# A context attention loop over pairs of heads, with all engine loops written out

## The chip, the cores and the metric

The kernel runs on one core of a Trainium2 chip. The metric is the device time of one execution in microseconds. The core's engines (TensorE, VectorE, ScalarE, GpSimd, and SyncE, which here only issues DMAs) each run their own list of instructions in order and meet through semaphores.

## What is computed

Two transformer layers over x (4, 256, 256), with a context of (4, 64, 256). The change lies in the attention of the second layer over the context and the sequence itself, and, by its loops, in the attention that opens that layer's ffn.

```python
x = x + L0_xattn(_layernorm(x), ctx, ctx)
x = x + L0_ffn(_layernorm(x), ...)
x = x + L1_xattn(_layernorm(x), ctx, ...)     # the stage that is changed
x = x + L1_ffn(_layernorm(x), ...)            # attention (16 heads of 128), then 4 experts, top 2

# L1_xattn: 16 query heads, 4 key/value heads, head size 128, L=256 rows, T=64 context keys
q = rms_norm((x @ wq).reshape(B, L, 16, 128), q_norm_w)
k = rms_norm((x @ wk).reshape(B, L, 4, 128), k_norm_w)
k_ctx = rms_norm((h_ctx_kv @ wk_ctx).reshape(B, T, 4, 128), k_norm_w)
q = q * cos + rotate_half(q) * sin
k = k * cos + rotate_half(k) * sin
k_full, v_full = concat([k_ctx, k]), concat([v_ctx, v])     # 64 + 256 keys, causal on the 256
scores = einsum(q, k_full) / sqrt(128) + mask
out = einsum(softmax(scores), v_full).reshape(B, L, 2048) @ wo
```

## The kernel before

Every matrix product is done in fp16 with each operand split into a high and a low half, as three passes (high by high and the two mixed ones). So nearly each value that comes out of PSUM is copied to its high half by ScalarE (the steps called `..._hi`) and subtracted from it into the low half by VectorE (`..._lo`).

The stage `layer1_ctx_attention` runs 16 turns, one for each pair of batch and key head (n); each has four slots, one for each query head (j). For a turn TensorE projects three blocks of keys (64 context rows and 256 own rows) and of values (`kv_project`, L841), four queries (`q_project`, L866), turns keys and queries (`k_turn` L859, `q_turn` L880), multiplies them (`score`, L889, with a bf16 matmul of the identity and a causal matrix, L901, ahead of each half, so that the mask is in PSUM already), turns the probabilities (`prob_turn`, L910), multiplies by the values (`attend`, L923) and projects the output (`out_project`, L937). The scores of one head are 128 rows by 512 columns, in two halves: columns 0 to 192 (the first 128 rows) and 192 to 512 (the others).

ScalarE squares the keys with a sum over each row (`k_squares`, L992), and the queries (`q_squares`, L1018, two operations a head), copies high halves, and takes exponentials from PSUM with a sum over the row (`exponent`, L1035, two operations a head). `prob_norm` (L1045) scales the first half of the probabilities. `prob_hi` (L1052) copies the turned probabilities, `piece_hi` (L1058) the high half of a piece of the next stage's weights, `group_out` (L1074) the sum of a turn's output. VectorE applies the rotary tables (`k_rows` L1138, `q_rope` L1158), takes the row maxima with two reduces (`row_max`, L1174, and the product for `exp_bias`, L1182), then `row_inv` (L1184): a reciprocal, and at L1192 the scaling of the second half. GpSimd raises the sums of squares to the power -1/2 (`k_inv` L1268, `q_inv` L1274), adds the two halves of the rotation (`k_sum` L1281, `rope_sum` L1287), adds a turn's output to x (`residual`, L1293) and splits the low half of a weight piece (`split_piece`, L1300). SyncE loads the four pieces of the next stage's weights of a turn (L827 to L836) into four buffers. All four count on one semaphore, and the four loads of a turn begin when all four pieces of the turn before have been split.

The order on each engine is written by hand in its `slots`. Nothing reorders it. Turn 0 and turn 15 stand outside the loop, and turns 1 to 14 are a hardware loop on each engine (`Fori`), so that addresses and the counts of the waits come from registers there.

The next stage (`layer1_attention`, from L1352) is built likewise: 16 turns of four heads, with `Fori` on all engines; its `row_max` already adds the mask with `tensor_tensor_reduce` (L1668), and GpSimd fills the mask at L1808 to L1811 at the stage's start.

## Time and profile before

| | |
|---|---|
| three runs | 828.64, 828.77, 827.91 us, median 828.64 |
| profiled execution | 828.12 us; its span 826.0 us |
| granted clock, mean over the span | 0.938 of full speed |
| TensorE busy | 710.7 us (86%), 6965 matmuls |
| VectorE busy | 665.5 us (81%), 1891 instructions |
| ScalarE busy | 575.9 us (70%), 1719 |
| GpSimd busy | 536.0 us (65%), 672 |
| DMA | 23.53 MB, mean 28 GB/s |
| context attention | about 65 to 426 us |
| attention of the ffn | about 427 to 756 us |

The shares are means over all stages. A busy time of TensorE is an upper bound, because the ends of its matmuls are modelled. The span runs from the first to the last recorded instruction. The table does not tell who waits for whom; for this the profile has a chain of waits, groups by line, and a timeline for each engine.

### The profile page before, as it was taken

The numbers are of one execution on the slowest core, as the hardware profiler recorded it, in microseconds if no ns is written. First come the engines' busy times: TensorE is split into PE (matmuls) and PEld (weight loads), VectorE is DVE, ScalarE is ACT, GpSimd is POOL, SyncE is SP. The second block draws the span as 40 slices with busy tenths as digits, with TensorE's granted clock in tenths as the row PEclk, the third lists the DMA queues.
The fourth block names the chain that finished last, engine by engine and source line by source line (L and its number), as shares of the span: only waits on it lengthen the run. The fifth ranks groups of instructions, "written<-read, shape, count | busy, mean of one in ns | idle before, by whom it ended". The sixth has DMA issues, their size and how long they took to land. (4 is left out here: it accounts for less than half of the span.)

```text
span 826.0 us, 25060 instructions
## 1 busy us (share of the span) xinstructions
PE 710.7 (86%) x6965; PEld 580.1 (70%) x6965; DVE 665.5 (81%) x1891; ACT 575.9 (70%) x1719; POOL 536.0 (65%) x672
## 2 busy tenths in 40 slices
PE   3545899999999999999846999999999999984787
PEld 2424677777777777777734788888888888873455
DVE  5987788888888888888868788888888888876687
ACT  6942688877777777887743777777777777773623
POOL 2662566666666776676664777778877777773223
PEclk9655999999999999999987999999999999996889
DMA  9301000000000000000013000000000000000000
GB/s 317 107 0 33 2 27 26 25 25 25 25 25 25 25 25 25 25 25 25 26 27 89 8 8 6 6 6 8 11 6 6 6 6 6 6 8 25 1 26 27
DMA packets 32430, 23.53 MB, mean 28 GB/s; under 512 B 6801, under 2 KB 30481, under 8 KB 31889
## 3 DMA queue, kind: packets, MB, share of 16 engines
q1 hardware_dynamic: 32400, 23.17, 9.5%
q8 instruction: 15, 0.25, 0.1%
q14 instruction: 15, 0.11, 0.0%
HBM read 22.11 MB, written 1.05 MB: 28 GB/s over the span
## 5 line engine op out<-in xcount | busy, mean ns | idle before, releaser
L1773 POOL TENSOR_TENSOR rope_a<-rope_a,rope_b 128x512 f32<-128x512 f32 x64 | 81.4, 1272 | 43.1 <-DVE rope_b L1651 43.0
L1427 PE MATMUL ps<-w_fqkv,hT 128*128 (+1 forms) x768 | 97.1, 276 | 1.5 <-DVE hT L247 1.5
L1766 POOL TENSOR_TENSOR rope_a<-qk_raw,tab_cos 128x512 f32<-128x512 f32 x64 | 82.3, 1285 | 24.7 <-DVE qk_raw L1635 24.2
L1041 ACT ACTIVATE prob<-ps,exp_bias,small 128x192 f32<-128x192 f32 (+1 forms) x128 | 71.2, 560 | 19.8 <-DVE exp_bias L1182 18.1
L1427 PEld LDWEIGHTS ps<-w_fqkv,hT 128*128 (+1 forms) x768 | 72.6, 99 | 12.1 <-DVE hT L247 1.9
L1291 POOL TENSOR_TENSOR rope_b<-rope_b 128x256 f32<-128x256 f32 x64 | 46.7, 729 | 50.0 <-DVE rope_b L1166 50.0
L1563 ACT ACTIVATE prob<-prob,neg_max 128x128 f32<-128x128 f32 (+1 forms) x128 | 57.4, 449 | 24.8 <-DVE neg_max L1668 22.9
L932 PE MATMUL ps<-probT,vpair 128*128 128x128 f16 (+1 forms) x768 | 64.0, 233 | 11.7 <-DVE probT L1199 10.3
L932 PEld LDWEIGHTS ps<-probT,vpair 128*128 (+1 forms) x768 | 52.7, 98 | 20.2 <-DVE probT L1199 17.9
L905 PE MATMUL ps<-kT,qkT 128*128 (+2 forms) x576 | 63.2, 238 | 0.0
L1556 ACT ACTIVATE qkT<-ps 128x512 f16<-128x512 f32 x64 | 38.3, 598 | 30.6 <-PE ps L1454 30.6
L945 PE MATMUL ps<-w_xo,oT 128*128 (+1 forms) x384 | 53.4, 274 | 2.0 <-DVE oT L1205 0.9
L874 PE MATMUL ps<-w_xq_moe,hT 128*128 (+1 forms) x768 | 55.1, 221 | 0.0
L1502 PE MATMUL ps<-w_fo,oT 128*128 (+1 forms) x384 | 53.7, 277 | 1.1 <-DVE oT L1688 1.1
L1440 PE MATMUL ps<-w_fqkv,hT 128*128 (+1 forms) x384 | 53.7, 277 | 0.0
L1682 DVE TENSOR_TENSOR probT<-ps,probT 128x384 f16<-128x384 f32 x64 | 35.4, 553 | 21.6 <-ACT probT L1579 21.6
L1572 ACT ACTIVATE prob<-prob,inv_sum 128x128 f32<-128x128 f32 (+1 forms) x128 | 51.4, 449 | 0.8 <-DVE inv_sum L1677 0.8
L874 PEld LDWEIGHTS ps<-w_xq_moe,hT 128*128 (+1 forms) x768 | 48.8, 99 | 1.4
L1635 DVE SCALAR_TENSOR_TENSOR qk_raw<-w_xkv,ps 128x512 f32<-128x512 f32 x64 | 43.7, 682 | 7.2 <-issue 5.1
L1178 DVE TENSOR_REDUCE neg_max<-ps 128x1 f32<-128x192 f32 (+1 forms) x128 | 47.9, 416 | 1.8 <-PE ps L905 0.6
L1279 POOL TENSOR_TENSOR small<-small,neg_half 128x2 f32<-128x2 f32 x64 | 45.3, 708 | 5.0
L1049 ACT ACTIVATE prob<-prob,inv_sum 128x192 f32<-128x192 f32 x64 | 29.1, 455 | 26.5 <-DVE inv_sum L1189 26.3
(233 smaller groups left out, 2193.0 us busy)
## 6 DMA issues: line engine op xcount, KB each, us to landing
w_fo<-in_L_xattn_wq SPq DMA_DIRECT2D x2, 1024.0 KB, 10.1
w_fo<-in_L_xattn_wo SPq DMA_DIRECT2D x2, 1024.0 KB, 5.3
piece<-in_L_ffn_wq SPq DMA_DIRECT2D x16, 128.0 KB, 2.1
piece<-in_L_ffn_wk SPq DMA_DIRECT2D x16, 128.0 KB, 2.2
piece<-in_L_ffn_wv SPq DMA_DIRECT2D x16, 128.0 KB, 2.3
piece<-in_L_ffn_wo SPq DMA_DIRECT2D x16, 128.0 KB, 2.3
piece<-in_L_ffn_we SPq DMA_DIRECT2D x32, 64.0 KB, 1.8
x<-in_x SPq DMA_DIRECT2D x2, 512.0 KB, 6.5
```

The source lines that it names most:

```text
L874: last = nc.tensor.matmul(q_rows[j % 2][:, P * t:P * t + P], hT[:, a, c, bass.ds(b * S + t * P, P)], m.w_xq[:, w, c, bass.ds(h * HD, HD)], ...
L905: last = nc.tensor.matmul(bank(2, at, at + width), m.qkT[:, j % 2, a, P * t:P * t + P], m.kT[:, n % 2, w, k0:k0 + width], start=False, sto ...
L932: last = nc.tensor.matmul(ps_o[:, o0:o0 + w_], m.vpair[:, n % 2, a, t], m.probT[:, j % 2, w, p0:p0 + w_], start=(t == 2 and i == 0), stop= ...
L945: last = nc.tensor.matmul(bank(5, 256 * t, 256 * t + 256), m.oT[:, j % 2, a, P * t:P * t + P], m.w_xo[:, w, h], start=(j == 0 and i == 0 a ...
L1041: nc.scalar.activation(m.prob[:, j % 2, a0:a1], bank(2, a0, a1), ACT.Exp, bias=m.exp_bias[:, j % 2, t:t + 1], scale=rq[:, j, t:t + 1], acc ...
L1427: last = nc.tensor.matmul(bank(j % 2, 256 * t, 256 * t + 256), hT[:, a, c, bass.ds(b * S + t * P, P)], m.w_fqkv[:, w, c, 0:2, bass.ds(h * ...
L1440: last = nc.tensor.matmul(bank(2, 256 * t, 256 * t + 256), hT[:, a, c, bass.ds(b * S + t * P, P)], m.w_fqkv[:, w, c, 2, bass.ds(h * HD, 2 ...
L1502: last = nc.tensor.matmul(bank(6, 256 * t, 256 * t + 256), m.oT[:, j % 2, a, P * t:P * t + P], m.w_fo[:, w, h], start=(j == 0 and i == 0 a ...
L1563: nc.scalar.activation(m.prob[:, j % 2, a0:a1], m.prob[:, j % 2, a0:a1], ACT.Exp, scale=-1.0, bias=m.neg_max[:, j % 2, t:t + 1], accum_out ...
L1572: nc.scalar.activation(m.prob[:, j % 2, a0:a1], m.prob[:, j % 2, a0:a1], ACT.Copy, scale=m.inv_sum[:, j % 2, t:t + 1]).then_inc(s["norm"], 1)
L1766: nc.gpsimd.tensor_tensor(m.rope_a[:, j % 2], qk_raw[j % 2], m.tab_cos[:].rearrange("p t k d -> p t (k d)"), ALU.mult).then_inc(s["ra"], 1)
L1773: nc.gpsimd.tensor_tensor(m.rope_a[:, j % 2], m.rope_a[:, j % 2], m.rope_b[:, j % 2], ALU.add).then_inc(s["rope"], 1)
```

## The change

In the context stage the work on queries is done for two heads at once: `q_project` takes matmuls of 256 columns (and is asked for in halves t), `q_turn`, `q_hi`, `q_lo`, `q_rope`, `rope_sum` are 512 wide. `q_squares` is one operation of 512 columns without a sum; a new step on VectorE, `q_sum`, adds up the squares for both heads, and `q_inv` has four columns. The causal matmuls go; the two blocks of own keys are laid out so that each half of the scores is one matmul a pass (`kT` becomes 448 columns, `k_turn` has four transposes), and `row_max` becomes a fill of one column and two `tensor_tensor_reduce` of scores plus mask, which write the sum into `prob`. `exponent` works on `prob` in place, and `prob_norm` scales both halves, so `row_inv` is the reciprocal alone. `attend` and `out_project` stand one slot later, with `out_hi` and `out_lo`. `piece_hi` stands ahead of `prob_hi`, `group_out` in slot 2, `residual` in slot 3. Each of the four pieces has a semaphore of its own and is loaded when its own buffer is free. The mask is filled in this stage, not in the next. The rotary tables are written for two heads (10 operations for 7). The two bf16 copies of L571 and L572 go.

In both attention stages, `Fori` on every engine becomes a Python `for`, so that each turn's instructions are written out with constants.

The diff, cut: runs of more than two removed lines are left out (the old functions stand above), and so are the same edits of the loops in the next stage; lines are moved left.

```diff
 def load(n):
...
+    for i, k in enumerate(("wq", "wk", "wv", "wo")):
+        done(sp, s["wlo"], 4 * n + i - 3)
+        if i < 3:
+            sp.dma_start(m.piece[:, i].rearrange("p (c d) -> p c d", c=C),
+                         wf[k][:, :, bass.ds(n * HD, HD)]).then_inc(s[f"load{i}"], 16)
+        else:
+            sp.dma_start(m.piece[:, 3], wf_o[:, n]).then_inc(s[f"load{i}"], 16)
 load(0)
-with sp.Fori(1, N) as n:
-    sp.wait_ge(s["wlo"], 4 * n)
+for n in range(1, N):
     load(n)
...
 def k_turn(n):
     pe.wait_ge(s["krope"], n + 1)
     pe.wait_ge(s["vlo"], 3 * n + 3)
-    for t in range(3):
-        last = nc.tensor.transpose(bank(6, P * t, P * t + P), k_a[:, t], m.ident)
+    for t, at in ((0, 128), (1, 64), (1, 256), (2, 384)):
+        last = nc.tensor.transpose(bank(6, at, at + P), k_a[:, t], m.ident)
     last.then_inc(s["kT"], 1)
...
+def q_project(n, jp, t):
+    b, h = n // G, (n % G) * G + 2 * jp
+    kp = 2 * n + jp
+    if t == 0:
+        done(pe, s["ra"], kp - 1)
+        done(pe, s["rb"], kp - 1)
+    for c in range(C):
+        for i, (a, w) in enumerate(PASSES):
+            last = nc.tensor.matmul(q_rows[jp][:, 256 * t:256 * t + 256],
+                                    hT[:, a, c, bass.ds(b * S + t * P, P)],
+                                    m.w_xq[:, w, c, bass.ds(h * HD, 2 * HD)],
+                                    start=(c == 0 and i == 0), stop=(c == C - 1 and i == 2))
+    if t == 1:
+        last.then_inc(s["q"], 1)
+def q_turn(n, jp):
+    kp = 2 * n + jp
+    pe.wait_ge(s["rope"], kp + 1)
+    done(pe, s["qhi"], kp)
+    done(pe, s["qlo"], kp)
+    for hp in range(2):
+        for t in range(2):
+            at = 256 * hp + P * t
+            last = nc.tensor.transpose(bank(1, at, at + P), qa[jp][:, 2 * t + hp], m.ident)
     last.then_inc(s["qT"], 1)
 def score(n, j):
     k = 4 * n + j
-    pe.wait_ge(s["qlo"], k + 1)
-    pe.wait_ge(s["qhi"], k + 1)
+    if j % 2 == 0:
+        pe.wait_ge(s["qlo"], 2 * n + j // 2 + 1)
+        pe.wait_ge(s["qhi"], 2 * n + j // 2 + 1)
     if j == 0:
         pe.wait_ge(s["klo"], n + 1)
         pe.wait_ge(s["khi"], n + 1)
-    done(pe, s["exp"], 2 * k)
     done(pe, s["max"], 2 * k)
...
+    for t, (a0, a1) in enumerate(halves_of_scores):
+        q0 = 256 * (j % 2) + P * t
         for i, (a, w) in enumerate(PASSES):
...
+            last = nc.tensor.matmul(bank(2, a0, a1), m.qkT[:, j // 2, a, q0:q0 + P],
+                                    m.kT[:, n % 2, w, P * t:P * t + a1 - a0], start=(i == 0), stop=(i == 2),
+                                    skip_group_check=True)
     last.then_inc(s["score"], 1)
 def prob_turn(n, j):
     k = 4 * n + j
-    pe.wait_ge(s["norm0"], k + 1)
-    pe.wait_ge(s["norm1"], k + 1)
+    pe.wait_ge(s["norm"], 2 * k + 2)
     done(pe, s["phi"], k)
     done(pe, s["plo"], k)
     pr = m.prob[:, j % 2]
-
     for at, src in ((0, 0), (128, 256), (256, 384), (384, 128)):
         last = nc.tensor.transpose(ps_pT[:, at:at + P], pr[:, src:src + P], m.ident)
...
+def slots(n, first, left):
     for j in range(4):
-        if not (last and j == 3):
+        if j < 3 or left >= 1:
             score(n + (j + 1) // 4, (j + 1) % 4)
         prob_turn(n, j)
-        if j == 0 and not last:
+        if j == 0 and left >= 1:
             kv_project(n + 1, 0)
-        if not (last and j >= 2):
-            q_turn(n + (j + 2) // 4, (j + 2) % 4)
+        if j == 0:
+            q_turn(n, 1)
+        if j == 2 and left >= 1:
+            q_turn(n + 1, 0)
+        if j == 1 and left >= 1:
+            kv_project(n + 1, 1)
+        if j == 2 and left >= 1:
+            k_turn(n + 1)
+        if j < 3 and left >= 1:
+            q_project(n + 1, int(j > 0), int(j != 1))
+        if j == 3 and left >= 2:
+            q_project(n + 2, 0, 0)
         if not (first and j == 0):
...
+            attend(n - (j == 0), (j - 1) % 4)
+        if not (first and j < 2):
+            out_project(n - (j < 2), (j - 2) % 4)
 m.ln_turn(pe, ln, tiles, 0)
 pe.wait_ge(ln["lo"], 2)
 kv_project(0, 0)
-q_project(0, 0)
+q_project(0, 0, 0)
+q_project(0, 0, 1)
 kv_project(0, 1)
-q_project(0, 1)
+q_project(0, 1, 0)
+q_project(0, 1, 1)
 q_turn(0, 0)
 k_turn(0)
-q_project(0, 2)
-q_turn(0, 1)
 pe.wait_ge(ln["lo"], 4)
 score(0, 0)
-q_project(0, 3)
...
+q_project(1, 0, 0)
+slots(0, True, N - 1)
+for n in range(1, N - 2):
+    slots(n, False, N - 1)
+slots(N - 2, False, 1)
+slots(N - 1, False, 0)
+attend(N - 1, 3)
+out_project(N - 1, 2)
 out_project(N - 1, 3)
...
+def q_squares(n, jp):
+    kp = 2 * n + jp
+    act.wait_ge(s["q"], kp + 1)
+    done(act, s["sqs"], kp)
+    nc.scalar.activation(squares, q_rows[jp], ACT.Square, scale=MEAN_SQ).then_inc(s["sq"], 1)
+def q_hi(n, jp):
+    kp = 2 * n + jp
+    act.wait_ge(s["qT"], kp + 1)
+    done(act, s["score"], 2 * kp - 2)
+    nc.scalar.activation(m.qkT[:, jp, 0], bank(1), ACT.Copy).then_inc(s["qhi"], 1)
 def exponent(n, j):
     k = 4 * n + j
     act.wait_ge(s["bias"], k + 1)
-    done(act, s["pT"], k - 1)
     done(act, s["inv"], k - 1)
-    for t, (a0, a1) in enumerate(((0, 192), (192, 512))):
-        nc.scalar.activation(m.prob[:, j % 2, a0:a1], bank(2, a0, a1), ACT.Exp,
+    for t, (a0, a1) in enumerate(halves_of_scores):
+        nc.scalar.activation(m.prob[:, j % 2, a0:a1], m.prob[:, j % 2, a0:a1], ACT.Exp,
                              bias=m.exp_bias[:, j % 2, t:t + 1], scale=rq[:, j, t:t + 1],
                              accum_out=m.row_sum[:, j % 2, t:t + 1]).then_inc(s["exp"], 1)
...
     k = 4 * n + j
     act.wait_ge(s["inv"], k + 1)
-    nc.scalar.activation(m.prob[:, j % 2, 0:192], m.prob[:, j % 2, 0:192], ACT.Copy,
-                         scale=m.inv_sum[:, j % 2, 0:1]).then_inc(s["norm0"], 1)
+    for t, (a0, a1) in enumerate(halves_of_scores):
+        nc.scalar.activation(m.prob[:, j % 2, a0:a1], m.prob[:, j % 2, a0:a1], ACT.Copy,
+                             scale=m.inv_sum[:, j % 2, t:t + 1]).then_inc(s["norm"], 1)
...
 def piece_hi(n, j):
-    if j == 0:
-        act.wait_ge(s["load"], 64 * (n + 1))
+    act.wait_ge(s[f"load{j}"], 16 * (n + 1))
...
 def slots(n, first, last):
     for j in range(4):
+        if not (first and j < 2):
+            out_hi(n - (j < 2), (j - 2) % 4)
+        if j == 2 and not first:
+            group_out(n - 1)
+        piece_hi(n, j)
         prob_hi(n, j)
...
         if not (last and j == 3):
             exponent(n + (j + 1) // 4, (j + 1) % 4)
         if j == 0:
-            q_hi(n, 2)
+            q_hi(n, 1)
         if j == 0 and not last:
             k_squares(n + 1)
         if j == 1 and not last:
             v_hi(n + 1)
+        if j == 2 and not last:
+            q_hi(n + 1, 0)
+            k_hi(n + 1)
         if not (last and j == 3):
             prob_norm(n + (j + 1) // 4, (j + 1) % 4)
...
+        if j % 2 == 0 and not last:
+            q_squares(n + 1, j // 2)
 m.ln_hi(act, ln, 0, 2)
 nc.scalar.preload_act_table(ACT.Exp)
...
 q_squares(0, 1)
 q_hi(0, 0)
 k_hi(0)
-q_squares(0, 2)
-q_hi(0, 1)
 exponent(0, 0)
 prob_norm(0, 0)
-q_squares(0, 3)
...
-with act.Fori(1, N - 1) as n:
+for n in range(1, N - 1):
...
+def q_rope(n, jp):
+    kp = 2 * n + jp
+    rows = q_rows[jp].rearrange("p (t d) -> p t d", t=4)
+    dve.wait_ge(s["sq"], kp + 1)
+    done(dve, s["qT"], kp - 1)
+    done(dve, s["rope"], kp)
+    nc.vector.tensor_tensor(qa[jp], rows, tabq_cos, ALU.mult).then_inc(s["ra"], 1)
+    nc.vector.tensor_tensor(halves(qb), swap_halves(rows), halves(tabq_sin), ALU.mult).then_inc(s["rb"], 1)
+def q_sum(n, jp):
+    kp = 2 * n + jp
+    dve.wait_ge(s["sq"], kp + 1)
+    done(dve, s["exp"], 4 * kp - 4)
+    sums = rq[:, 2 * jp:2 * jp + 2].rearrange("p h t -> p t h")
+    nc.vector.tensor_reduce(sums, squares.rearrange("p (t h d) -> p t h d", t=2, h=2), AX.X,
+                            ALU.add).then_inc(s["sqs"], 1)
+def q_lo(n, jp):
+    kp = 2 * n + jp
+    dve.wait_ge(s["qhi"], kp + 1)
+    nc.vector.tensor_tensor(m.qkT[:, jp, 1], bank(1), m.qkT[:, jp, 0],
                             ALU.subtract).then_inc(s["qlo"], 1)
 def row_max(n, j):
     k = 4 * n + j
     dve.wait_ge(s["score"], k + 1)
...
+    done(dve, s["pT"], k - 1)
+    nc.vector.memset(m.max_gate[:], 0.0)
+    for t, (a0, a1) in enumerate(halves_of_scores):
+        nc.vector.tensor_tensor_reduce(m.prob[:, j % 2, a0:a1], bank(2, a0, a1), m.mask[:, a0:a1], 1.0, -3e38,
+                                       ALU.add, ALU.max,
+                                       m.neg_max[:, j % 2, t:t + 1]).then_inc(s["max"], 1)
     dve.wait_ge(s["max"], 2 * k + 2)
-    dve.wait_ge(s["rq"], k + 1)
-    nc.vector.tensor_tensor(m.exp_bias[:, j % 2], m.neg_max[:, j % 2], rq[:, j], ALU.mult).then_inc(s["bias"], 1)
+    dve.wait_ge(s["rq"], 2 * n + j // 2 + 1)
+    nc.vector.scalar_tensor_tensor(out=m.exp_bias[:, j % 2], in0=m.neg_max[:, j % 2], scalar=-1.0,
+                                   in1=rq[:, j], op0=ALU.mult, op1=ALU.mult).then_inc(s["bias"], 1)
 def row_inv(n, j):
     k = 4 * n + j
     dve.wait_ge(s["exp"], 2 * k + 2)
-    done(dve, s["norm0"], k - 1)
-    done(dve, s["norm1"], k - 1)
+    done(dve, s["norm"], 2 * k - 2)
     nc.vector.reciprocal(m.inv_sum[:, j % 2], m.row_sum[:, j % 2]).then_inc(s["inv"], 1)
...
     for j in range(4):
         if not (last and j == 3):
             row_max(n + (j + 1) // 4, (j + 1) % 4)
+        if not (first and j < 2):
+            out_lo(n - (j < 2), (j - 2) % 4)
         prob_lo(n, j)
-        if not (last and j >= 2):
-            q_lo(n + (j + 2) // 4, (j + 2) % 4)
+        if j % 2 and not last:
+            q_rope(n + 1, j // 2)
         if j == 2 and not last:
...
+            q_sum(n + 1, 0)
         if not (last and j == 3):
             row_inv(n + (j + 1) // 4, (j + 1) % 4)
-        out_lo(n, j)
+        if j == 0:
+            q_lo(n, 1)
         if j == 0 and not last:
             k_rows(n + 1)
         if j == 1 and not last:
             v_lo(n + 1)
+        if j == 2 and not last:
+            q_lo(n + 1, 0)
+            k_lo(n + 1)
+        if j == 3 and not last:
+            q_sum(n + 1, 1)
 m.ln_stats(dve, ln, tiles)
 m.ln_apply(dve, ln, tiles)
...
 k_lo(0)
-q_rope(0, 2)
-q_lo(0, 1)
+dve.wait_ge(s_mask, 3)
 row_max(0, 0)
...
-with dve.Fori(1, N - 1) as n:
+for n in range(1, N - 1):
...
+def q_inv(n, jp):
+    kp = 2 * n + jp
+    sums = rq[:, 2 * jp:2 * jp + 2].rearrange("p h t -> p (h t)")
+    pool.wait_ge(s["sqs"], kp + 1)
+    nc.gpsimd.tensor_tensor(sums, sums, eps, ALU.add).then_inc(s["rq0"], 1)
+    pool.wait_ge(s["rq0"], kp + 1)
+    nc.gpsimd.tensor_tensor(sums, sums, m.neg_half[:, 0:4], ALU.pow).then_inc(s["rq"], 1)
...
+def rope_sum(n, jp):
+    kp = 2 * n + jp
+    pool.wait_ge(s["ra"], kp + 1)
+    pool.wait_ge(s["rb"], kp + 1)
+    nc.gpsimd.tensor_tensor(qa[jp], qa[jp], qb, ALU.add).then_inc(s["rope"], 1)
...
 def split_piece(n, j):
     k = 4 * n + j
-    if j == 0:
-        pool.wait_ge(s["load"], 64 * (n + 1))
+    pool.wait_ge(s[f"load{j}"], 16 * (n + 1))
...
             k_sum(n + 1)
         if j == 0 and not last:
             k_inv(n + 1)
...
+        if j % 2 and not last:
+            rope_sum(n + 1, j // 2)
+        if j >= 2 and not last:
+            q_inv(n + 1, j - 2)
+        if j == 3 and not first:
             residual(n - 1)
         split_piece(n, j)
 m.ln_rstd(pool, ln, tiles)
...
+pool.wait_ge(s_mask, 1)
+nc.gpsimd.tensor_copy(m.mask[:, 0:128], m.cst("causal")).then_inc(s_mask, 1)
+nc.gpsimd.tensor_copy(m.mask[:, 384:512], m.cst("causal")).then_inc(s_mask, 1)
 nc.gpsimd.memset(eps, 1e-6).then_inc(s_pre, 1)
 pool.sem_inc(s["x"], 1)
 pool.wait_ge(s_pre, 1)
 k_inv(0)
 k_sum(0)
+rope_sum(0, 0)
 q_inv(0, 0)
-rope_sum(0, 0)
+rope_sum(0, 1)
 q_inv(0, 1)
...
         sp.dma_start(m.piece[:, i, 0:P], w[:, n // 2, bass.ds((n % 2) * P, P)]).then_inc(s["load"], 16)
 load(0)
-with sp.Fori(1, N) as n:
+for n in range(1, N):
     sp.wait_ge(s["wlo"], 2 * n)
     load(n)
...
```

## Rows read from the trace of the kernel before

**Rows 1.** Stretches: us, PE busy, PEld, DVE, ACT, POOL, PEclk, DMA share, GB/s

```profile
216.51:237.67 21.16, 20.18 (x229) 16.62 (x228) 17.90 (x54) 16.96 (x63) 14.71 (x25) 1.00 0.09 25
...
500.00:518.48 18.48, 18.38 (x175) 15.68 (x174) 15.30 (x46) 14.14 (x40) 14.39 (x16) 1.00 0.03 7
```

**Rows 2.** ScalarE's timeline: start, us, line, operation, [idle before, releaser]

```profile
91.23 0.60 ACT L1056 ACTIVATE probT<-ps 128x512 f16<-128x512 f32 x1 [0.46 <-PE ps L920]
...
110.50 0.60 ACT L1056 ACTIVATE probT<-ps 128x512 f16<-128x512 f32 x1
...
216.51 0.60 ACT L1056 ACTIVATE probT<-ps 128x512 f16<-128x512 f32 x1
...
237.67 0.60 ACT L1056 ACTIVATE probT<-ps 128x512 f16<-128x512 f32 x1
```

**Rows 3.** TensorE's timeline, in the first turn and in the loop

```profile
90.59 0.60 PE L920 MATMUL ps<-const,prob 128*128 128x128 f32 x4
...
91.36 0.83 PE L855 MATMUL ps<-w_xkv,hT 128*128 128x128 f16 x12
...
238.06 1.43 PE L855 MATMUL ps<-w_xkv,hT 128*128 x12
```

**Rows 4.** Timeline at the stage's end, SyncE's issue and ScalarE

```profile
410.56 0.34 SPq L831 DMA_DIRECT2D piece<-in_L_ffn_wo  x1
...
412.80 0.42 ACT L1066 ACTIVATE w_fqkv<-piece 128x256 f16<-128x256 f32 x1 [0.91 <-DMA piece<-in_L_ffn_wo]
```

**Rows 5.** ScalarE's timeline, first turn, exponent and sums

```profile
91.78 0.51 ACT L1041 ACTIVATE prob<-ps,exp_bias,small 128x192 f32<-128x192 f32 x1
92.28 0.61 ACT L1041 ACTIVATE prob<-ps,exp_bias,small 128x320 f32<-128x320 f32 x1
92.79 0.20 ACT L1041 ACTIVATION_READ_ACCUMULATOR prob<-ps,exp_bias,small 128x1 f32 x1
...
93.80 0.23 ACT L999 ACTIVATION_READ_ACCUMULATOR xn<-ps 128x1 f32 x1
```

**Rows 6.** GpSimd's and VectorE's timelines, first turn, k_inv and k_rows

```profile
94.39 0.86 POOL L1272 TENSOR_TENSOR small<-small,neg_half 128x3 f32<-128x3 f32 x1
...
95.58 0.86 DVE L1144 SCALAR_TENSOR_TENSOR xn<-ps,small,rope_a 128x128 f32<-128x128 f32 x3
...
96.36 0.60 DVE L1148 SCALAR_TENSOR_TENSOR xn<-ps,small,rope_a 128x128 f32<-128x128 f32 x2
```

**Rows 7.** Groups by line, shapes apart: busy us, mean ns | idle before

```profile
L1773 POOL TENSOR_TENSOR rope_a<-rope_a,rope_b 128x512 f32<-128x512 f32 x64 | 81.4, 1272 | 43.1 <-DVE rope_b L1651 43.0
...
L1658 DVE TENSOR_TENSOR qkT<-ps,qkT 128x512 f16<-128x512 f32 x64 | 44.1, 689 | 1.2 <-ACT qkT L1556 1.2
...
L1192 DVE TENSOR_SCALAR_CACHE_REDUCE prob<-prob,inv_sum 128x320 f32<-128x320 f32 x64 | 35.0, 546 | 2.3
...
L1668 DVE CUSTOM_DVE_ANT_0 prob<-ps,mask 128x256 f32<-128x256 f32 x64 | 26.9, 420 | 0.0
```

**Rows 8.** exp_bias: count, ns min/median/max; then GpSimd and VectorE in time

```profile
L1182 DVE TENSOR_TENSOR exp_bias<-neg_max,small x64: 160/461/567, 88.2 to 417.2; 128x2 f32<-128x2 f32 x64
...
106.60 0.73 POOL L1314 TENSOR_TENSOR xn<-piece,ws_row 128x256 f32<-128x256 f32 x1
...
106.81 0.55 DVE L1182 TENSOR_TENSOR exp_bias<-neg_max,small 128x2 f32<-128x2 f32 x1
```

**Rows 9.** Timeline of the first layer, GpSimd and VectorE

```profile
26.91 4.08 POOL L429 TENSOR_TENSOR w_xq_moe<-w_fo,w_xq_moe 128x2048 f16<-128x2048 f32 x1 [2.29 <-ACT w_xq_moe L522]
...
29.44 1.21 DVE L597 TENSOR_REDUCE small<-xn 128x16 f32<-128x1024 f32 x1
```

**Rows 10.** DMA queues, 90 to 122 us, then 122 to 405: packets, MB, share

```profile
q8 instruction: 3, 0.05, 0.6%
...
q8 instruction: 1, 0.02, 0.0%
```

**Rows 11.** ScalarE's timeline, the next stage's loop

```profile
605.46 0.60 ACT L1549 ACTIVATE vpair<-ps 128x512 f16<-128x512 f32 x1 [0.38 <-PE ps L1440]
```

179 lines of the change are left out of this document (33 added, 146 removed).

## The prediction, made before the change was run

> **What bounds the kernel now.** I read the page's forty slices first. Two long loops fill slices 4 to 19 (context attention) and 22 to 35 (the attention of the second layer's ffn). No engine is full in the first. In one turn of it (16 turns, one for each pair of batch and key head, four query heads each) VectorE works 17.90 of 21.16 us, ScalarE 16.96, GpSimd 14.71 [rows 1]. TensorE looks full with 20.18, but its ends are modelled. Counted in columns, with 0.83 us for 12 matmuls of 128 columns [rows 3], less the tail of the last, it has about 16.5 us to do. So the turn is set by a ring of waits that passes through all engines.
>
> The second view is ScalarE's timeline, from one copy of the turned probabilities to the same one a turn later: 19.27 us in the first turn, 21.16 in a later one [rows 2]. The first turn stands outside the loop, with constant addresses. It does less (no output projection in its first slot, no group sum, no residual), some 0.65 us on TensorE, 0.6 on ScalarE, 1.3 on GpSimd. The rest is a price of the loop: the same 12 matmuls of the key projection take 0.83 us in the first turn and 1.43 us inside the loop [rows 3]. The third view is the end of the stage: ScalarE waits 0.91 us for the last of four weight pieces, whose issue had begun only when all pieces before were split [rows 4]. Behind it in ScalarE's order stand the copy of the turned probabilities and all that follows. In the loop this landing lies just under the same spot.
>
> The other loop is near TensorE's own limit: 18.38 of 18.48 us busy [rows 1], and 17.45 us by columns.
>
> **The change, part by part.** I follow one turn of the new order from the start of prob_turn(n, 0), time 0, and end at the same step a turn later. Durations are from the rows; an engine can take its next operation about 0.08 us before the last one's recorded end, and a hand-over between engines costs about 0.04.
>
> Slot 0. TensorE's four transposes are read by ScalarE 0.64 us after they start (90.59 to 91.23, [rows 2, 3]). prob_hi takes 0.60, exponent runs from 1.14 to 2.34 (1.20 from the first start to the last accumulator's end, [rows 5]), q_hi of two heads 0.60, k_squares 0.89: they end at 3.63. GpSimd then does k_inv (1.14, of it 0.86 the power, [rows 6]). It is late: in the slot before it had rope_sum (512 wide, 1.27, [rows 7]), q_inv (1.0), the residual (1.27) and a split_piece (1.5), so it begins at 3.84, not at 3.67. k_rows takes 1.38 (0.86 and 0.60, [rows 6]) and ends at 6.40.
>
> Slot 1. Behind k_rows on VectorE waits row_max(n, 2). The new form writes scores plus mask: 0.42 us for 256 columns [rows 7], so 0.35 and 0.49 for 192 and 320, with the reads of the maximum 0.77 in all, against 0.75 for the two old reduces. exp_bias follows. exponent(n, 2) runs 7.32 to 8.52. VectorE meanwhile does out_lo, prob_lo and q_rope for two heads (two of 0.69, [rows 7]), so row_inv, which stands behind q_rope, is 0.8 us late; prob_norm (both halves now on ScalarE, 0.90: the rows of exponent without the reads, [rows 5]) ends at 10.43.
>
> Slot 2. prob_turn(n, 2) at 10.48; ScalarE has out_hi, group_out and piece_hi ahead of prob_hi and comes to it at 11.43; exponent to 13.13, q_hi, k_hi of 448 columns to 14.07, k_lo to 14.88. Slot 3. score(n+1, 0) waits for k_lo; its 1,536 columns cost what 12 matmuls of 128 do, 0.83 with the tail. row_max ends at 16.77, exponent at 18.01, row_inv again behind q_rope at 18.98, prob_norm at 19.92. prob_turn(n+1, 0) starts at 19.97. GpSimd's chain (rope_sum from 18.95, then 4.86 us to k_inv) gives the same 19.97: both rings close together.
>
> So a turn costs **about 20.0 us** against 21.16. What this sum holds: **removed** on the ring are the four-landing wait (each piece now has its own semaphore and is loaded when its buffer is free, so a load has most of a turn for its 2 us), VectorE's share of the normalising (0.55 a head, [rows 7]), the two bf16 matmuls a head, and the register work. **Added** are 0.3 us a head for the second prob_norm half on ScalarE, which has slack, q_sum on VectorE (two of 0.68, as for a 512-wide operation), a rope_sum twice as wide, and three places where a step for two heads stands ahead of one that is due. That attend and out_project run one slot later costs nothing: their readers have a slot of slack, the tightest being attend(n, 2), which waits 0.5 us for out_lo(n, 1) and still leaves score(n+1, 1) ready when VectorE is. If that cover is gone, the 0.5 shows in full.
>
> exp_bias: its record is 160 ns at the least and 461 in the median, and it ends with GpSimd's operation in flight (106.81 for 0.55, GpSimd's 106.60 for 0.73, [rows 8]). Two of the three on my ring then meet an operation of GpSimd; I took 0.16 to 0.5, which is in the sum. q_sum has one source in SBUF and at the end of slot 3 starts together with rope_sum. A reduce of this kind ran 1.21 us in the middle of a GpSimd operation of 4.08 [rows 9], its normal time. I price the meeting at nothing; were one to wait, 0.6 us a turn, 9 in all. The Trainium skill, SBUF — State Buffer, section Who interferes with whom, says that a tensor_reduce never contends for the shared port on trn2, though a tensor_tensor with two SBUF inputs does. By that rule the 9 us stay out; by its rule on two inputs alone they would not appear either.
>
> The sum: 14 turns (n = 1 to 14) save 1.19 each: 16.7. Turn 0 had no loop cost and gets the new order: it gives back 0.5 (19.8 against 19.27). The last turn, from its first prob_hi to its last, was 13.2 us and loses the landing wait: by the same steps 11.4, saves 1.8. The start of the stage needs two q projections of two heads, a third cosine or sine table per kind on VectorE (0.9 us, mostly while k_inv is awaited) and the mask on GpSimd (1.1 us, before it is asked for anything): costs 1.0, between 0 and 2. Context stage: 17.0 saved.
>
> The second loop is only written out. TensorE runs at its column rate there already, so the most that can go is 18.48 less 17.45, 1.0 us a turn; the least is nothing. Its ring passes v_hi (ScalarE waited 0.38 us for the projection, [rows 11]), and I count 0.14 a turn for register work ahead of it, near the low end, since VectorE's and ScalarE's other register work lies under their operations: 2.0 in all. The mask moved out of this stage's start hid behind statistics on VectorE: nothing. SyncE's loops: nothing.
>
> 828.1 (the profiled execution; its span is 826.0) less 17.0 and 2.0 is 809.1. The median of the runs is 0.5 higher: **809.5**.
>
> **The rivals.** (a) *The forecast*, 803 to 817, chance 0.62. (b) *The written-out loops give more*: the second loop comes near its column limit (a further 6 to 10 us) or the ring turns in 19.4 us; 794 to 803, chance 0.16. For it: the loop's cost on TensorE is large where it can be seen [rows 3]. Against: nothing is seen in the other loop. (c) *The new order eats the gain*: GpSimd is in the ring with no slack. If its chain of rope_sum, q_inv, residual, split_piece, k_inv is 1.2 us longer than I have it, k_rows and all behind it on VectorE move by that, each turn takes 21.2 and 826 to 829 is left, or any value from 817; chance 0.14 (0.04 of it within 0.2%). (d) *Slower*: instruction blocks are waited for. At 0.9 us each on TensorE: 809.5 and 36, 846; with those of ScalarE and VectorE up to 860. It decides from 0.48 us a block. Against it stands the first turn; chance 0.08.
>
> **How the numbers follow.** Cases (a) and (b) and 0.08 of (c) are faster by over 0.2%, which is about what a measurement of this kernel can tell from no change: 0.86. Same: 0.04. Slower: (d) and a rest of (c), 0.10. The range leaves out (d), the far end of (b) and the top of (c): 799 to 822.
>
> **What would show it.** In the changed profile the copies of turned probabilities should lie a turn of 20.0 us apart, with slots near 4.8, 6.0, 4.8 and 4.4; the 12 matmuls of the key projection should take 0.83 everywhere; ScalarE's wait for a piece should be gone; k_inv should start within 0.3 us after k_squares ends; VectorE's row_inv should stand behind q_rope in slots 1 and 3; the second loop's turn should be 18.3; TensorE should have about 6,280 matmuls; and the instruction queue some 55 blocks. I am wrong if a turn is under 19.3 or over 20.7, if idle time without a releaser shows on TensorE, or if row_max waits for more than k_rows.

## The result, and the profile of the changed kernel

The changed kernel took 820.3 us (median of five runs, 818.9 to 822.1) against 828.6 for the kernel before: a ratio of 0.990 (0.988 to 0.993). It is faster by 8.3 us, inside the range, but by less than half of the 19 forecast. Its profiled execution took 819.3 us, with a span of 817.5.

The page's busy times and its two instruction queues (packets, MB, share):

```profile
PE 666.4 (82%) x6277; PEld 556.5 (68%) x6277; DVE 632.8 (77%) x1892; ACT 582.0 (71%) x1527; POOL 505.3 (62%) x576
...
q8 instruction: 52, 0.85, 0.4%
q14 instruction: 45, 0.37, 0.2%
```

One turn of each loop (the columns of [rows 1]):

```profile
235.38:255.88 20.50, 17.16 (x188) 14.89 (x186) 15.82 (x54) 17.16 (x51) 13.38 (x19) 1.00 0.09 27
505.50:523.79 18.29, 18.25 (x174) 15.85 (x172) 15.24 (x47) 14.25 (x40) 13.76 (x16) 1.00 0.04 9
```

Every engine has less to do in a turn than before, by 3.0 us on TensorE and 2.1 on VectorE, except ScalarE (0.2 more), and the turn is only 0.7 shorter. ScalarE's timeline gives the slots, which answer to [rows 2]:

```profile
235.38 0.60 ACT L1055 ACTIVATE probT<-ps 128x512 f16<-128x512 f32 x1 [0.17 <-PE ps L915]
...
240.11 0.62 ACT L1055 ACTIVATE probT<-ps 128x512 f16<-128x512 f32 x1
...
246.47 0.59 ACT L1055 ACTIVATE probT<-ps 128x512 f16<-128x512 f32 x1
...
251.45 0.60 ACT L1055 ACTIVATE probT<-ps 128x512 f16<-128x512 f32 x1 [0.47 <-PE ps L915]
...
255.88 0.60 ACT L1055 ACTIVATE probT<-ps 128x512 f16<-128x512 f32 x1 [0.18 <-PE ps L915]
```

Slots of 4.73, 6.36, 4.98 and 4.43, against 4.8, 6.0, 4.8 and 4.4 of the working. Slot 1 is the one that is off, and GpSimd's and VectorE's timelines show why:

```profile
233.76 1.27 POOL L1307 TENSOR_TENSOR rope_b<-rope_b,qk_raw 128x512 f32<-128x512 f32 x1 [3.15 <-DVE qk_raw L1163]
...
235.27 1.02 POOL L1295 TENSOR_TENSOR small<-small,neg_half 128x4 f32<-128x4 f32 x1
236.26 1.27 POOL L1314 TENSOR_TENSOR x<-x,qk_raw 128x512 f32<-128x512 f32 x1
...
238.93 0.19 POOL L1285 TENSOR_TENSOR small<-small 128x3 f32<-128x3 f32 x1
...
240.09 0.87 DVE L1141 SCALAR_TENSOR_TENSOR xn<-ps,small,rope_a 128x128 f32<-128x128 f32 x3 [1.75 <-POOL small L1287]
```

From rope_sum to k_inv GpSimd took 5.17 us (233.76 to 238.93) where the sum had 4.86. Nearly all of it is q_inv, a sum and a power of four columns: 1.27 us (234.99 to 236.26) for the 1.0 counted. k_squares had ended at 238.39 already, so k_inv began 0.54 us after it, where the prediction had 0.3 at most.

Where the time went, from the first and last copies of turned probabilities of each stage, against the prediction's terms:

| us | forecast | measured |
|---|---|---|
| start of the context stage | +1.0 | +0.7 |
| turn 0 | +0.5 | +1.4 (19.27 to 20.72) |
| turns 1 to 14 | -16.7 | -9.5 (21.18 to 20.5 each) |
| last turn | -1.8 | +0.5 (13.18 to 13.69) |
| between the loops | 0 | +0.4 |
| loop of the ffn's attention | -2.0 | -4.3 |
| from its last copy to the end | 0 | +2.2 |
| sum | -19.0 | -8.6 |

### The profile page after: what moved, and what is told of

The parts are those of the page before. It is cut to its first block and busy times, and to the rows that moved or that the text cites. A ratio compares the mean times of both kernels' runs of the same rounds, so it can differ in the third digit from the quotient of the medians.

```text
span 817.5 us, 19222 instructions
## 1 busy us (share of the span) xinstructions
PE 666.4 (82%) x6277; PEld 556.5 (68%) x6277; DVE 632.8 (77%) x1892; ACT 582.0 (71%) x1527; POOL 505.3 (62%) x576
## 5 line engine op out<-in xcount | busy, mean ns | idle before, releaser
L1443 PE MATMUL ps<-w_fqkv,hT 128*128 128x256 f16 x768 | 95.9, 275 | 1.5 <-DVE hT L244 1.5
L1039 ACT ACTIVATE prob<-prob,exp_bias,small 128x192 f32<-128x192 f32 (+1 forms) x128 | 75.5, 593 | 28.7 <-DVE exp_bias L1191 28.6
L1443 PEld LDWEIGHTS ps<-w_fqkv,hT 128*128 128x128 f16 x768 | 73.3, 99 | 9.9 <-DVE hT L244 1.9
L1048 ACT ACTIVATE prob<-prob,inv_sum 128x192 f32<-128x192 f32 (+1 forms) x128 | 58.3, 508 | 15.3 <-DVE inv_sum L1198 14.5
L902 PE MATMUL ps<-kT,qkT 128*128 128x192 f16 (+1 forms) x384 | 53.1, 275 | 18.7 <-DVE kT L1152 16.7
L927 PEld LDWEIGHTS ps<-probT,vpair 128*128 128x128 f16 x768 | 55.5, 98 | 18.1 <-issue 14.6
L1186 DVE CUSTOM_DVE_ANT_0 prob<-ps,mask 128x192 f32<-128x192 f32 (+1 forms) x128 | 48.9, 419 | 21.6 <-issue 20.9
L871 PE MATMUL ps<-w_xq_moe,hT 128*128 128x256 f16 x384 | 54.4, 281 | 0.0
L1518 PE MATMUL ps<-w_fo,oT 128*128 128x256 f16 x384 | 53.3, 276 | 1.1 <-DVE oT L1704 1.1
L940 PE MATMUL ps<-w_xo,oT 128*128 128x256 f16 x384 | 53.1, 275 | 0.3 <-DVE oT L1209 0.3
L1456 PE MATMUL ps<-w_fqkv,hT 128*128 128x256 f16 x384 | 53.0, 275 | 0.0
```

The source lines that it names most:

```text
L871: last = nc.tensor.matmul(q_rows[jp][:, 256 * t:256 * t + 256], hT[:, a, c, bass.ds(b * S + t * P, P)], m.w_xq[:, w, c, bass.ds(h * HD, 2 ...
L902: last = nc.tensor.matmul(bank(2, a0, a1), m.qkT[:, j // 2, a, q0:q0 + P], m.kT[:, n % 2, w, P * t:P * t + a1 - a0], start=(i == 0), stop= ...
L927: last = nc.tensor.matmul(ps_o[:, o0:o0 + w_], m.vpair[:, n % 2, a, t], m.probT[:, j % 2, w, p0:p0 + w_], start=(t == 2 and i == 0), stop= ...
L940: last = nc.tensor.matmul(bank(5, 256 * t, 256 * t + 256), m.oT[:, j % 2, a, P * t:P * t + P], m.w_xo[:, w, h], start=(j == 0 and i == 0 a ...
L1039: nc.scalar.activation(m.prob[:, j % 2, a0:a1], m.prob[:, j % 2, a0:a1], ACT.Exp, bias=m.exp_bias[:, j % 2, t:t + 1], scale=rq[:, j, t:t + 1],
L1048: nc.scalar.activation(m.prob[:, j % 2, a0:a1], m.prob[:, j % 2, a0:a1], ACT.Copy, scale=m.inv_sum[:, j % 2, t:t + 1]).then_inc(s["norm"], 1)
```

## The experiments

### The loops alone, and the loops put back

The kernel before with all loops written out, and the changed kernel with the context stage's loops kept:

```diff
-            with pe.Fori(1, N - 1) as n:
+            for n in range(1, N - 1):
```

> The kernel before with nothing changed but the loops of both attention stages written out on all engines. Theory (the hardware loop's register work sits in the ring of waits of the context stage): its turn falls from 21.18 us to 20.3 (20.0 to 20.6) in turns 1 to 14, the ffn's attention turn from 18.48 to 18.29 as in the changed kernel, total 828.6 - 12 - 4 = 812 us (808 to 817); the pairs of heads then lose time of their own. Rival (the loop costs only where it lies under other work, and the pairs bring the gain): the context turn stays at 21.0 or more and only the ffn's 4 us go, 823 to 826 us.

Measured: 816.9 us, ratio 0.984 (0.982 to 0.986). Turns of 20.06 from the seventh on, 18.29 in the other loop.

> The changed kernel with the hardware loops put back in the context stage alone. Theory (register work in the ring): the turn goes from 20.53 back up by 0.6 to 1.2 us, total 829 to 837 us. Rival (the pairs bring the gain): the turn goes up by 0.2 or less, 820 to 823 us.

Measured: 847.8 us, ratio 1.023 (1.021 to 1.025), turns of 22.67: the theory's direction, at nearly twice its most. So the loops' price in the ring is 1.1 us a turn in the old order and 2.1 in the new one, and the part that looked like housekeeping does more than the whole change: with it alone the old order beats the changed kernel by 3.4 us.

### GpSimd's residual, twice

```diff
-                    if j == 3 and not first:
-                        residual(n - 1)
+                    if j == 0 and n >= 2:        # residual_later, behind k_inv
+                        residual(n - 2)
+                    if j == 3 and last:
+                        residual(n - 1)
+                    if j == 2 and not first:     # residual_slot2 instead, ahead of q_inv
+                        residual(n - 1)
```

> The changed kernel with GpSimd's residual moved from slot 3, ahead of k_inv, to slot 0 of the next turn, behind k_inv. Theory (GpSimd's chain of rope_sum, q_inv, residual, split_piece, k_inv closes the ring, and k_squares is 0.45 us behind it): a turn falls from 20.53 by 0.4 to 20.1, total 814 us (812 to 816). Rival (another ring, through row_inv and prob_norm on ScalarE, is as long): 20.4 or more, 818 to 820 us.

Measured: 817.0 us, ratio 0.985 (0.984 to 0.987), turns of 20.42. The turn is the rival's (20.4 or more) and not the theory's 20.1. k_inv did start with the end of k_squares, but VectorE's exp_bias of head 2 now fell beside GpSimd:

```profile
238.25 1.26 POOL L1314 TENSOR_TENSOR x<-x,qk_raw 128x512 f32<-128x512 f32 x1
...
240.28 0.67 POOL L1332 TENSOR_TENSOR w_fqkv<-xn,w_fqkv 128x256 f16<-128x256 f32 x1
...
240.43 0.54 DVE L1191 SCALAR_TENSOR_TENSOR exp_bias<-neg_max,small 128x2 f32<-128x2 f32 x1
```

> The changed kernel with GpSimd's residual moved from slot 3 to the start of slot 2, where GpSimd is idle for over 1 us. In residual_later k_inv began 0.45 us earlier but the turn fell by 0.1 only, since exp_bias of head 2 took 0.54 instead of 0.16 us beside the residual. Theory (the collision ate the gain): now k_inv is early and only a short k_sum is beside exp_bias, a turn takes 20.05 to 20.2, total 813 us (811 to 815). Rival (the ring is closed elsewhere at 20.4, and the collision was beside the path): 20.4, 816 to 818 us.

Measured: 812.3 us, ratio 0.981 (0.978 to 0.983), turns of 20.04, and exp_bias as it is without GpSimd:

```profile
240.23 0.16 DVE L1191 SCALAR_TENSOR_TENSOR exp_bias<-neg_max,small 128x2 f32<-128x2 f32 x1
```

Here the theory, made after residual_later had missed, held: the ring runs through GpSimd's chain, and in residual_later one collision of 0.38 us on VectorE had eaten the gain.

### The order on VectorE and ScalarE

row_inv_first moves row_inv ahead of q_rope in slot 3. pairs_reordered is residual_slot2 with three more moves: k_squares ahead of q_hi in slot 0, the second q_squares ahead of prob_norm in slot 2, and the second q_rope to the end of slot 2. The edits of VectorE's order:

```diff
+                        q_rope(n + 1, 1)         # end of slot 2, pairs_reordered
...
-                    if j % 2 and not last:
-                        q_rope(n + 1, j // 2)
+                    if j == 1 and not last:
+                        q_rope(n + 1, 0)
...
+                    if j == 3 and not last:      # row_inv_first, behind row_inv
+                        q_rope(n + 1, 1)
```

> The changed kernel with VectorE's row_inv ahead of q_rope in slot 3. Theory (GpSimd's chain closes the ring): q_rope ends 0.45 us later, so does all of GpSimd's chain, and the turn goes up by 0.4 to 20.9, total 826 us (824 to 828). Rival (the ring runs through row_inv, which is 0.84 us late behind q_rope): the turn falls by up to 0.8, 808 to 814 us.

Measured: 834.3 us, ratio 1.006 (1.005 to 1.008): 21.2 us a turn, and 22.5 in every third. The direction is the theory's, but a turn at full clock went up by 0.7 us for the 0.4 expected, and the longer ones have a second part: in them TensorE's granted clock falls to half. Stretches of that kernel (columns as in [rows 1]):

```profile
201.90:205.10 3.20, 0.88 (x16) 0.91 (x17) 2.38 (x12) 0.80 (x3) 2.85 (x4) 1.00 0.13 41
205.30:208.50 3.20, 3.20 (x22) 2.54 (x20) 2.87 (x7) 2.86 (x10) 1.27 (x2) 0.50 0.14 40
```

TensorE was busy for 0.88 of the 3.2 us before it fell from 2.4 to 1.2 GHz.

> The changed kernel with residual at the start of slot 2, k_squares ahead of q_hi in slot 0, q_squares(n+1, 1) ahead of prob_norm in slot 2, and VectorE's q_rope(n+1, 1) at the end of slot 2, where VectorE waited 1.07 us for the scores, instead of ahead of row_inv in slot 3. Theory (three places where a step for two heads stands ahead of one that is due): k_squares 0.45 earlier, row_inv 0.5 earlier; a turn takes 19.3 to 19.7, total 805 us (802 to 809). Rival (q_rope in slot 2 delays row_max by as much as row_inv gains): 20.0 or more, 812 to 817 us.

Measured: 812.1 us, ratio 0.981 (0.979 to 0.983), turns of 20.00. The theory missed and the rival's range holds: against residual_slot2 (20.04) the three moves bring nothing. With them exp_bias of two heads took 0.57 and 0.69 us beside GpSimd, where it had taken 0.16. How much of the lost gain is this, and how much the rival's later row_max, no run separates.

### The parts of the change one by one, on the old order

old_own_loads adds to old_loops_out a semaphore for each piece. old_attend_later then moves attend and what follows it:

```diff
-                    attend(n, j)
+                    if not (first and j == 0):
+                        attend(n - (j == 0), (j - 1) % 4)
+                    if not (first and j < 2):
+                        out_project(n - (j < 2), (j - 2) % 4)
```

> old_loops_out with the change's own semaphore and early load for each weight piece. Theory (there the four-piece landing binds in the first turns, which took 20.4 to 20.9 where later ones took 20.06, and in the last one): all turns take 20.06, the last 13.6 or less for 15.6, total 812.5 us (811 to 814). Rival (landing is beside the path): 816 to 817 us.

Measured: 817.5 us, ratio 0.987 (0.985 to 0.990). The last turn fell from 15.59 to 12.44 us (in old_loops_out it held a wait of 1.91 us for a load, and a fall of TensorE's clock), but turns 1 to 14 took 20.56. Both theories missed. In old_loops_out exp_bias of head 2 started 10 ns ahead of a GpSimd operation:

```profile
299.47 0.73 POOL L1314 TENSOR_TENSOR xn<-piece,ws_row 128x256 f32<-128x256 f32 x1
300.28 0.70 POOL L1317 TENSOR_TENSOR w_fqkv<-xn,w_fqkv 128x256 f16<-128x256 f32 x1
...
300.27 0.16 DVE L1182 TENSOR_TENSOR exp_bias<-neg_max,small 128x2 f32<-128x2 f32 x1
```

and in old_own_loads 10 ns behind it:

```profile
302.49 0.67 POOL L1317 TENSOR_TENSOR w_fqkv<-xn,w_fqkv 128x256 f16<-128x256 f32 x1
...
302.50 0.68 DVE L1183 TENSOR_TENSOR exp_bias<-neg_max,small 128x2 f32<-128x2 f32 x1
```

In old_loops_out itself exp_bias of this head took 0.33, 0.30, 0.72 and 0.61 us in turns 2 to 5, which were 20.48, 20.42, 20.86 and 20.74 long; in the later ones up to 14 it took 0.16, and they took 20.06. In the same four turns ScalarE waited 0.94 to 1.38 us for a load, as here in turn 2:

```profile
137.06 0.42 ACT L1066 ACTIVATE w_fqkv<-piece 128x256 f16<-128x256 f32 x1 [0.98 <-DMA piece<-in_L_ffn_wo]
```

Each is longer than 20.06 by what exp_bias took above 0.16, and 0.22 to 0.25 more. In old_own_loads, where no load is waited for, the turns are longer by exp_bias's 0.5 alone. So of such a wait of about a microsecond at most 0.25 counted.

> old_own_loads with attend, out_project, out_hi and out_lo one slot later, as in the change, heads still one by one. Theory (TensorE waited 0.25 and 0.53 us for prob_lo ahead of attend, and score stands behind it): the turn falls from 20.06 to 19.6 to 19.9, total 808 to 811 us: this part of the change is worth time, and the pairs lose it. Rival (score had slack, and group_out now stands ahead of prob_hi of head 2): 20.0 to 20.3, 812 to 816 us.

Measured: **785.9 us**, ratio 0.950 (0.948 to 0.952), turns of 18.48. The gain is several times what I expected, and it beats both kernels. Its turn:

```profile
205.64:224.13 18.49, 17.78 (x227) 15.52 (x227) 16.88 (x54) 16.12 (x65) 14.76 (x26) 1.00 0.10 31
```

TensorE's longest wait in the stage of old_loops_out was for prob_lo ahead of attend (us in total, times, longest us):

```profile
PE ps L932 <- DVE probT L1199: 16.8, 36, 2.6
```

It is gone from the list, and the four exp_bias of a turn, 2.3 us in old_own_loads (0.54, 0.68, 0.50, 0.54), take 0.76 (0.16, 0.24, 0.20, 0.16). Two of them now begin 0.5 us into a GpSimd operation of 0.73 and so end soon. The other two run in the middle of GpSimd's power of two columns, and it doesn't hold them up:

```profile
219.51 0.71 POOL L1289 TENSOR_TENSOR small<-small,neg_half 128x2 f32<-128x2 f32 x1
...
219.62 0.16 DVE L1189 TENSOR_TENSOR exp_bias<-neg_max,small 128x2 f32<-128x2 f32 x1
```

If all four are on the path, that is 1.5 of the 2.1 us. No run separates it from the wait for prob_lo.

> old_attend_later with the hardware loops put back in the context stage. Theory (register work in the ring cost 1.12 us in the old order and 2.15 in pairs): the turn goes from 18.48 to 19.6 to 20.7, total 802 to 818 us. Rival (with attend a slot later TensorE has slack for it): under 19.0, under 794 us.

Measured: 830.9 us, ratio 1.004 (1.002 to 1.006), turns of 21.6. The loop costs 3.1 us a turn here, more than I expected. The key projection's groups of 6 and 12 matmuls, to be set beside [rows 3], and the same in old_attend_later below:

```profile
216.25 0.84 PE L857 MATMUL ps<-w_xkv,ctxT 128*128 x6
217.01 1.41 PE L857 MATMUL ps<-w_xkv,hT 128*128 x12
```

```profile
219.18 0.50 PE L857 MATMUL ps<-w_xkv,ctxT 128*128 128x128 f16 x6
219.52 0.83 PE L857 MATMUL ps<-w_xkv,hT 128*128 128x128 f16 x12
```

Register work is not all of that price. The loop also shifts the engines against each other: here exp_bias of one head starts beside the residual in each turn,

```profile
211.66 1.26 POOL L1308 TENSOR_TENSOR x<-x,qk_raw 128x512 f32 x1
...
211.83 1.11 DVE L1189 TENSOR_TENSOR exp_bias<-neg_max,small 128x2 f32<-128x2 f32 x1
```

and the four of a turn take 2.5 us for 0.76, up to 1.7 of the 3.1. Between pairs_in_loop and the changed kernel they differ by 0.35 a turn (1.0 and 0.66), between the kernel before and old_loops_out by 0.14.

> The changed kernel with attend, out_project, out_hi and out_lo back in their own slots, as before the change. Theory (moving them later is worth time in either order; alone it was worth 20.56 to 18.48): the turn goes up by 1 to 2.5 us to 21.5 to 23, total 835 to 856 us. Rival (in pairs the turn is closed by VectorE's and ScalarE's order of steps for two heads, so TensorE's order is beside it): under 20.9, under 826 us.

This undoes the move in the changed kernel. Measured: 904.8 us, ratio 1.094 (1.091 to 1.097), turns of 25.4 to 26.7. The direction is the theory's, the size over twice its most. TensorE's clock also falls once or twice in a turn; the turns with a mean clock of 0.93 take 25.4 to 25.6 and those with 0.87 take 26.3 to 26.7. At about 1 us a fall, my estimate from these and from row_inv_first, the falls explain 1 to 2 us of the 5 to 6. The rest isn't taken apart. One such stretch:

```profile
285.00:311.00 26.00, 19.67 (x176) 16.68 (x174) 15.68 (x53) 17.63 (x51) 13.46 (x19) 0.87 0.07 21
```

### The scores, and who scales the probabilities

> old_attend_later (heads one by one, attend a slot later, 18.48 us a turn) with the change's scores: no causal matmuls, kT of 448 columns, mask and maximum by tensor_tensor_reduce, exponent in place, prob_norm of both halves on ScalarE. What then still parts it from the changed kernel is the work on queries in pairs and the places of group_out, piece_hi and residual. Theory (the pairs cost the 2.0 us between 18.48 and 20.53): the turn stays at 18.0 to 18.6, total 778 to 788 us. Rival (the new scores cost it): 19.5 us or more a turn, over 800 us.

Measured: 810.3 us, ratio 0.979 (0.977 to 0.981), turns of 19.95. The theory falls: 1.5 of the 2.05 us between 18.48 and 20.53 are in the new scores. Left were the mask or the second half of prob_norm on ScalarE:

```diff
-                for t, (a0, a1) in enumerate(halves_of_scores):
-                    nc.scalar.activation(m.prob[:, j % 2, a0:a1], m.prob[:, j % 2, a0:a1], ACT.Copy,
-                                         scale=m.inv_sum[:, j % 2, t:t + 1]).then_inc(s["norm"], 1)
+                nc.scalar.activation(m.prob[:, j % 2, 0:192], m.prob[:, j % 2, 0:192], ACT.Copy,
+                                     scale=m.inv_sum[:, j % 2, 0:1]).then_inc(s["norm"], 1)
...
+                nc.vector.tensor_scalar(m.prob[:, j % 2, 192:512], m.prob[:, j % 2, 192:512],
+                                        m.inv_sum[:, j % 2, 1:2], None, ALU.mult, ALU.add,
+                                        accum_out=m.norm_sum[:, j % 2, 0:1]).then_inc(s["norm1"], 1)
```

> single_new_scores (19.95 us a turn) with the second half of the probabilities scaled on VectorE again, beside ScalarE's first half. Theory (both halves one after the other on ScalarE take 0.91 us where the two engines side by side took 0.6, four times a turn on the ring): the turn falls to 18.5 to 18.9, total 786 to 793 us. Rival (another part of the new scores costs it: the fill, the mask, exponent from SBUF): 19.5 us or more, over 802 us.

Measured: 789.1 us, ratio 0.953 (0.950 to 0.956), turns of 18.67: the scaling was 1.3 of the 1.5. In single_new_scores ScalarE does both halves in a row, and prob_turn begins 0.96 after their start:

```profile
254.01 0.91 ACT L1049 ACTIVATE prob<-prob,inv_sum 128x192 f32<-128x192 f32 x2 [0.45 <-DVE inv_sum L1195]
...
254.97 0.66 PE L917 MATMUL ps<-const,prob 128*128 128x128 f32 x4 [0.45 <-ACT prob L1049]
```

In old_attend_later the halves lie side by side, and it begins 0.65 after:

```profile
204.21 0.46 ACT L1054 ACTIVATE prob<-prob,inv_sum 128x192 f32<-128x192 f32 x1 [0.45 <-DVE inv_sum L1196]
...
204.21 0.55 DVE L1199 TENSOR_SCALAR_CACHE_REDUCE prob<-prob,inv_sum 128x320 f32<-128x320 f32 x1
...
204.86 0.63 PE L922 MATMUL ps<-const,prob 128*128 128x128 f32 x4
```

The same edit on the changed kernel and on residual_slot2:

> The changed kernel with the same edit: the second half of the probabilities scaled on VectorE. Theory (the same 0.3 us a head on the ring in pairs): the turn falls from 20.53 to 19.3 to 19.9, total 803 to 811 us. Rival (in pairs VectorE has no room for 0.63 us a head ahead of k_rows and q_lo): 20.3 us or more, 816 us or more.

Measured: 833.1 us, ratio 1.006 (1.004 to 1.008), turns of 21.35.

> residual_slot2 (20.04 us a turn) with the second half of the probabilities scaled on VectorE. Theory: 18.9 to 19.4 us a turn, total 796 to 804 us, and against single_norm_split it shows what the pairs themselves cost (0.3 to 0.7 us a turn). Rival (pairs fill VectorE): 19.9 us or more, over 810 us.

Measured: 824.4 us, ratio 0.995 (0.994 to 0.997), turns of 20.80. Here the rival was right, twice. With heads in pairs VectorE has two-head operations ahead of what is due, and 0.63 us more goes straight to k_lo, for which the scores of the next turn wait. In the changed kernel and then in pairs_norm_split:

```profile
250.16 0.81 PE L902 MATMUL ps<-kT,qkT 128*128 128x192 f16 x6 [0.93 <-DVE kT L1152]
```

```profile
275.56 0.81 PE L904 MATMUL ps<-kT,qkT 128*128 128x192 f16 x6 [1.55 <-DVE kT L1154]
```

### The clock in the last turn

TensorE's timeline in the last turn of the changed kernel, attend and out_project of two heads:

```profile
405.30 1.76 PE L927 MATMUL ps<-probT,vpair 128*128 128x256 f16 x12 [1.41 <-DVE oT L1209]
406.85 1.48 PE L940 MATMUL ps<-w_xo,oT 128*128 128x256 f16 x6
...
410.57 0.99 PE L927 MATMUL ps<-probT,vpair 128*128 128x256 f16 x12 [1.16 <-DVE oT L1209]
411.40 0.82 PE L940 MATMUL ps<-w_xo,oT 128*128 128x256 f16 x6
```

and its stretches there, with the granted clock at 1.2 and at 2.4 GHz:

```profile
405.00:408.00 3.00, 2.70 (x18) 2.21 (x19) 0.91 (x3) 2.30 (x7) 2.06 (x3) 0.50 0.02 5
410.00:413.00 3.00, 2.04 (x22) 1.71 (x22) 1.34 (x5) 2.69 (x9) 1.99 (x3) 1.00 0.00 0
```

```diff
+                    if left == 0:
+                        done(pe, s["ra"], 2 * N)
+                        done(pe, s["rb"], 2 * N)
+                        for i in range(8 if j < 3 else 4):
+                            nc.tensor.matmul(q_rows[1][:, 0:256], hT[:, 0, i % 2, 0:P], m.w_xq[:, 0, i % 2, 0:256],
+                                             start=True, stop=True)
```

> The changed kernel with 28 matmuls of 256 columns, whose result nobody reads, in the last turn of the context stage, where TensorE waits. Theory (its clock fell to 1.2 GHz there after idle time, and attend and out_project took 1.76 and 1.48 us for 0.99 and 0.82): at 2.4 GHz the last turn takes 11.9 to 12.5 us for 13.70 (first to last copy of turned probabilities), in spite of the added work. Rival (the last turn is set by group_out ahead of prob_hi): 13.4 or more. The total says less: what the clock does in the last stage moves it by 2 us.

Measured: 818.8 us, ratio 0.989 (0.987 to 0.991), the last turn 12.87 us, between the two expectations. It settles nothing on what keeps the clock up: it fell at 397 us here, ahead of the added work, and turn 14 took 21.53 instead of 20.5. residual_slot2 had the same without it (turn 14 of 21.05, last turn 12.81). So in these two turns a fall costs about 1 us, wherever it comes; whether the added work could prevent it stays open.

## Why the prediction was right or wrong

The kernels, each one part further than the last, give the context turn as a ladder (turns 8 to 13 of each):

| kernel | turn, us | step |
|---|---|---|
| before | 21.2 | |
| loops written out | 20.06 | -1.1 |
| own semaphore for each piece | 20.56 | +0.5 |
| attend, out_project a slot later | 18.48 | -2.1 |
| new scores, scaling split as before | 18.67 | +0.2 |
| scaling on ScalarE alone | 19.95 | +1.3 |
| queries in pairs, and the rest of the order | 20.5 | +0.6 |

The steps depend on their order: the scaling on ScalarE costs 1.3 with single heads and brings 0.8 in pairs. The +0.5 of the semaphores is the shift onto GpSimd's operation and not a cost of the loads.

**The sign and the ring were right.** The turn is closed by waits through all engines, and GpSimd's chain is in it without slack, as rival (c) feared; residual_slot2 showed it by 0.5 us a turn. The second loop's turn was 18.29 for 18.3, and TensorE has 6277 matmuls for 6,280. (The last addition of the forecast should give 809.6.)

**The term that failed is the turn**: 20.5 for 20.0, so that turns 1 to 14 saved 9.5 for 16.7 and turn 0 lost 1.4 for 0.5. It was mis-sized in GpSimd's chain (5.17 for 4.86 us, which made k_rows and slot 1 late) and in slot 2 (4.98 for 4.8). There k_lo ended 3.5 us after the slot's copy, as in the working, but the scores began 0.21 us after its end (249.95 to 250.16), for a hand-over counted as 0.04:

```profile
249.34 0.61 DVE L1152 TENSOR_TENSOR kT<-ps,kT 128x448 f16<-128x448 f32 x1
...
250.16 0.81 PE L902 MATMUL ps<-kT,qkT 128*128 128x192 f16 x6 [0.93 <-DVE kT L1152]
```

The prediction's last sign of being wrong, that row_max waits for more than k_rows, was met too: it sat idle for 1.07 us until these scores. The working held that wait, the list of signs did not.

"That attend and out_project run one slot later costs nothing" was true, and missed the point: I asked what the move might cost and not what it frees. It is the change's largest part. I also counted VectorE's share of the scaling as removed from the ring and put its other end on ScalarE, "which has slack". Slack over a turn is not slack at that place, where the two halves had been done at once. With single heads this cost 1.3 us a turn. In the pairs of the changed kernel the move was right all the same: undoing it costs 0.8, since there VectorE has the fuller order.

**The loads** I credited with a part of the gain. A wait as in [rows 4] cost at most 0.25 us in a turn of the loop, more in the last one (not parted there from the clock), and the shift of some 10 ns that came with its removal cost 0.5 us a turn.

**exp_bias.** I took 0.16 to 0.5 as a detail of the sum. In the changed kernel the four of a turn take 0.66 us in all, so they are no part of its miss; they are part of the ladder, with 2.3 us in old_own_loads. One takes 0.16 us when free and, beside a residual, a rope_sum or a weight split on GpSimd, about what is left of that operation: up to 0.72 beside a split, up to 1.17 beside a residual (pairs_attend_now). The Trainium skill, SBUF — State Buffer, section Who interferes with whom, has a VectorE instruction with two SBUF inputs contend with a GpSimd instruction that reads SBUF; the rows on these operations agree. The row of GpSimd's power does not: it reads SBUF too, and exp_bias took 0.16 us in the midst of it. There the measurement decides. q_sum beside rope_sum took 0.66 us, its time elsewhere, so its place in that section, which I weighed in the prediction, holds too.

**The last turn** was forecast 1.8 shorter and came out 0.5 longer. Some 1 us of that is the clock. In residual_slot2 and busy_last_turn, where the fall came a turn earlier, it took 12.81 and 12.87, still 1.4 over the 11.4 of the working. That rest isn't taken apart, and neither is turn 0's.

**The second loop** gave 4.3 for 2.0: 0.19 a turn for the 0.14 counted, and 1.3 in its last turn, which in the kernel before ran in part at half clock (14.56 for 13.31 us). **The last stage**, whose code didn't change, took 2.2 us more, and the clock is all that I see differ (the whole stretch after the last copy, before the change and after it):

```profile
749.78:826.00 76.22, 52.89 (x370) 34.72 (x368) 55.59 (x125) 29.57 (x39) 24.95 (x12) 0.84 0.07 22
```

```profile
739.08:817.50 78.42, 55.37 (x370) 35.60 (x368) 55.59 (x125) 29.53 (x39) 24.93 (x12) 0.80 0.06 21
```

VectorE, ScalarE and GpSimd have the same busy time to 0.04 us, with the same counts; TensorE has 2.5 more at 0.80 for 0.84 of its clock. I had no term for that, and neither the 1.3 nor the 2.2 can be put down to the written-out loop. In the traces of the other kernels, which share the written-out code of the second loop and the last stage, the loop's last turn took 13.3 to 14.6 us (13.3 at full clock in old_attend_later, 14.5 in old_loops_out) and the last stage 76.1 (row_inv_first) to 78.8 (busy_last_turn). So how the clock falls there is luck to a forecast, and a difference of 2 us between two totals says less than the length of a turn.

**Instruction fetch** costs nothing seen: 52 and 45 blocks ([rows 10] had a handful), and no idle of TensorE's matmuls in the context stage without a releaser. Its weight loads have 14.0 us of such idle ahead of attend, where the matmuls themselves waited for out_lo; before the change they had 26 us of it in all. The Trainium skill, Runtime: NRT & Kernel Launch, section Instruction fetch mechanics, says that the next block is fetched while the present one runs, and this trace agrees.

## What to carry to other kernels

In a ring of hand-ordered engines, test each part of a rewrite by itself: here one part, four moved calls, was worth 2.1 us a turn, two others gave most of it back, and the sum looked like a small gain. A step that two engines do side by side can be shorter on the path than the same step on the one with more slack; whether it is depends on what stands behind it in each engine's order (1.3 us a turn for it here, 0.8 against). Where a tiny VectorE operation with two SBUF inputs is on the path, look at what GpSimd runs at that very time, and give nothing for a schedule that is right by 10 ns.

## What the runs showed of the hardware that I had not expected

- A hardware loop's price depends on the order around it: 1.1, 2.1 and 3.1 us a turn in three orders of the same work. In the last, up to 1.7 of it is exp_bias shifted onto GpSimd's operations.
- exp_bias, two columns wide, takes 0.16 us, and up to 1.17 when a GpSimd operation of 256 or 512 columns has started 10 ns or more ahead of it. Beside GpSimd's power of two or four columns (old_attend_later, pairs_norm_split) it takes 0.16.
- TensorE's granted clock falls to half within such a loop, about once per three turns in row_inv_first (turns of 21.2 us), once or twice per turn in pairs_attend_now (26), and each fall adds 1.0 to 1.3 us to the turn (22.5 for 21.2). The length of the turn doesn't decide it: at 21.35 us in pairs_norm_split and at 22.67 in pairs_in_loop the granted clock stayed at 1.00.
- GpSimd's power takes 0.71, 0.86 and 1.02 us for two, three and four columns.
